# A four-layer convolution network on one core: another order of work between the layers, and the last warp's sums moved to TensorE

**Profile.** One profiled execution on the slowest core, in us unless ns is written; L12 is line 12 of the kernel. 1 busy time (PEld: TensorE's weight loads), 2 busy tenths in 40 slices (PEclk: granted clock), 3 DMA queues, 4 the chain that ended last, 5 costly groups with the idle time before them and its releaser, 6 DMA issues.

```text
span 4191.5 us, 97819 instructions
## 1 busy us (share of the span) xinstructions
PE 3220.0 (77%) x41448; PEld 2068.8 (49%) x41448; DVE 3108.6 (74%) x5290; ACT 1539.5 (37%) x2289; POOL 109.4 (3%) x285
## 2 busy tenths in 40 slices
PE   3699579977896779977797779967798779975107
PEld 1366236644464536644464545644465545653106
DVE  6600869968797769958797778958798687955992
ACT  1032146423552236413452236413453235514321
POOL 0000000000000000000000000000000000000000
PEclk9899689978898889978898789978899689987555
DMA  1000000110001000010001000010001000010000
GB/s 42 16 2 19 19 1 3 33 35 16 2 18 52 1 16 3 18 51 16 2 18 35 18 17 2 18 51 16 1 14 39 18 16 2 3 51 16 0 16 16
DMA packets 27071, 76.93 MB, mean 18 GB/s; under 512 B 5600, under 2 KB 23392, under 8 KB 23392
## 3 DMA queue, kind: packets, MB, share of 16 engines
q1 hardware_dynamic: 26592, 70.26, 5.3%
HBM read 41.34 MB, written 16.06 MB: 14 GB/s over the span
## 4 chain that ended last, share of the span: by engine, by line
DVE 45%; PE 30%; issue 16%; ACT 4%; DVEq 2%; DMA 2%; SPq 1%; POOL 0%; ACTq 0%; POOLq 0%
DVE arena_v L1636 13%; DVE xP L1442 10%; DVE arena_v L1628 8%; PE bank L545 7%; PE bank L726 3%; PE bank L809 3%; PE bank L667 2%; PE bank L835 2%; PE bank L819 2%; PE bank L637 2%; PE bank L766 2%; PE bank L906 2%; PE bank L684 1%; DVE h L1442 1%; DVE gmax L1596 1%
## 5 line engine op out<-in xcount | busy, mean ns | idle before, releaser
L1628 DVE TENSOR_TENSOR arena_v<-arena_v,hr_f 128x392 f32<-128x392 f32 x1600 | 863.1, 559 | 70.7 <-ACT arena_v L1185 43.6
L667 PE MATMUL bank<-S,w_qk 64*128 64x448 f16 x8400 | 816.1, 351 | 0.4 <-ACT qa L1130 0.4
L1636 DVE TENSOR_TENSOR arena_v<-arena_v 128x392 f32<-128x392 f32 x1280 | 714.6, 558 | 3.9
L667 PEld LDWEIGHTS bank<-S,w_qk 64*128 64x128 f16 x8400 | 402.3, 93 | 399.5 <-issue 5.7
L1442 DVE SCALAR_TENSOR_TENSOR xP<-S,w_w_l,xP 128x3136 f32<-128x3136 f32 x128 | 445.8, 3483 | 8.3 <-DVE arena_v L1847 0.9
L766 PE MATMUL bank<-h,w_off 64*128 64x385 f16 (+3 forms) x3456 | 315.9, 340 | 144.9 <-ACT off L1169 126.6
L684 PE MATMUL bank<-S,w_v 64*64 64x224 f16 x16800 | 420.9, 257 | 0.9 <-issue 0.9
L684 PEld LDWEIGHTS bank<-S,w_v 64*64 64x64 f16 x16800 | 406.4, 106 | 22.1 <-issue 21.5
L1181 ACT ACTIVATE arena_v<-off,hatk 128x392 f32<-128x392 f32 x640 | 335.0, 610 | 96.5 <-DVEq L1711 94.6
L766 PEld LDWEIGHTS bank<-h,w_off 64*128 64x128 f16 x3456 | 177.5, 98 | 277.5 <-issue 151.3
L1169 ACT ACTIVATE off<-bank,w_div 64x392 f32<-64x392 f32 x256 | 149.0, 582 | 347.1 <-PE bank L766 343.6
(11 more groups left out here) (209 smaller groups left out, 4181.8 us busy)
## 6 DMA issues: line engine op xcount, KB each, us to landing
arena_v<-heads SPq DMA_DIRECT2D x112, 224.0 KB, 4.0
h<-in_x SPq DMA_DIRECT2D x8, 1568.0 KB, 6.6
off<-xV SPq DMA_DIRECT2D x8, 1568.0 KB, 7.2
out<-off SPq DMA_DIRECT2D x8, 1568.0 KB, 5.2
heads<-qa SPq DMA_DIRECT2D x16, 196.0 KB, 2.2
hr_f<-in_off_l SPq DMA_DIRECT2D x1, 1152.0 KB, 5.5
p<-in_p_l SPq DMA_DIRECT2D x2, 112.0 KB, 2.8
w_w_l<-in_w_l SPq DMA_DIRECT2D x1, 192.0 KB, 2.4
```

The costliest lines, as they stand in the source:

```text
L667: last = mm(two[im], w_qk[ps, wl, t, :], st[ps, hl, RC * c + dy:RC * c + dy + RC, dx:dx + W], start=(t == 0 and n == 0), stop=(t == K5 * K ...
L1628: op((ky, kx, "m"), V.tensor_tensor(rc(out, W), rc(wx[:, kx, :], W), hr[:, r0 + ky:r0 + ky + SUBR, kx:kx + W], ALU.mult))
L1636: op((ky, kx), V.tensor_tensor(row, row, wtmps[:, kx % 2], ALU.add))
```

**Starting point.**

| | us |
|---|---|
| median of 3 runs (4186.31 to 4202.34) | 4197.12 |
| the profiled execution, its time | 4193.39 |
| the profiled execution, its span | 4191.5 |
| PE busy | 3220.0 (77%) |
| DVE busy | 3108.6 (74%) |
| ACT busy | 1539.5 (37%) |
| start of VectorE's first attention reciprocal (L1522) in two successive steps | 3226.04 and 3703.32 |
| 4110 to 4130: PE busy, and its granted clock | 19.97, clock 0.50 |

**Computes.**

```python
x = x + _L0_conv_ref(_gn(x), ...)   # a 1x3 conv, a gram of x with its shifts, and a 5x5 depthwise conv (t8)
x = x + _L1_conv_ref(_gn(x), ...)   # linear attention: 25-tap aggregated q, k, v; two sets of heads; a projection
x = x + _L2_conv_ref(_gn(x), ...)   # offsets from a 3x3 conv, then a warp:
    coords = offs + grid
    cy = jnp.clip(coords[..., 0], 0.0, H - 1)
    cx = jnp.clip(coords[..., 1], 0.0, W - 1)
    ...
    v_t = v_lt + fy * (v_rt - v_lt)
    v_b = v_lb + fy * (v_rb - v_lb)
    out = v_t + fx * (v_b - v_t)
x = x + _L3_conv_ref(_gn(x), ...)   # clustering by cosine similarity, and two 1x1 convs
```

**Patch.** In the head, TensorE, ScalarE and VectorE take up the end of layer 2 and the attention in another order: the second set of heads comes ahead of layer 3's means and of `att_base`; the first two parts of `l1_att` come ahead of `l3_dots` and of the norms, and the norms are spread two at a time over the other parts. `std` is split into `root` and `scaled`, and `scale_of` into `var_of` and `inverse_of`, so that the two parts can be called at different places. TensorE's `gn3` moves from the end of the body to the start of the next head. Around layer 0's output, VectorE takes `l0_add(p, 0)` ahead of the warp's first step, and two of the `l0_t8` taps behind it, ahead of the last part of `l0_add`. In the last pair's warp alone, `l2_step_summed` replaces `l2_step`: VectorE makes 25 products and 5 weighted rows a step in a ring of four buffers, and TensorE sums them in PSUM with 30 matmuls by the identity (`l2_sum`); VectorE adds the total to `x`.

```diff
+SUM_ITEMS = []
+for _ky in range(TAPS):
+    for _kx in range(TAPS):
+        SUM_ITEMS.append((_ky, _kx))
+        if _ky and _kx == 1:
+            SUM_ITEMS.append((_ky - 1, "y"))
+SUM_ITEMS.append((TAPS - 1, "y"))
...
+            def l2_sum(s):
+
+                for n, (ky, k) in enumerate(SUM_ITEMS):
+                    g = s * len(SUM_ITEMS) + n
+                    if g == 0:
+                        pe.wait_ge(pa.free.sem, pa.free.at(PAIRS - 1, PA_USES))
+                    pe.wait_ge(item_made.sem, item_made.at(0, g + 1))
+                    b = pa.banks[2 + s % 2] if k == "y" else pa.banks[ky % 2]
+                    first, end = (ky == 0, ky == TAPS - 1) if k == "y" else (k == 0, k == TAPS - 1)
+                    mm(b[:, 0:SUB], wt["ident"][:, :], wring[:, g % 4, :], start=first, stop=end)\
+                        .then_inc(item_summed.sem, 1)
...
             def head(p, v, u):
 
-                if v is not None:
+                if u is not None:
+                    gn3(u)
+                if p is not None:
+                    gn0(p)
+                if v is not None:
+                    heads(v, 1)
                     att_base(v, 0)
                     att_base(v, 1)
-                if p is not None:
-                    gn0(p)
-                if v is not None:
-                    heads(v, 1)
                 if u is not None:
                     l3_centres(u)
                 if v is not None:
...
                     att_base(v, 3)
                 if u is not None:
                     l3_through(u)
+                if v is not None:
+                    l1_att(v, 0, 2)
+                if u is not None:
                     l3_dots(u)
-                    for g in range(6):
+                    l3_norm(u, 0)
+                g = 1
+                for k in range(2, len(ATT)):
+                    if v is not None:
+                        l1_att(v, k, k + 1)
+                    if u is not None:
                         l3_norm(u, g)
-
-                def between(k):
-                    if u is not None and k >= 1:
-                        l3_norm(u, 5 + k)
-
-                if v is not None:
-                    l1_att(v, between)
-                elif u is not None:
-                    for k in range(len(ATT)):
-                        between(k)
-                if u is not None:
-                    for g in range(5 + len(ATT), 2 * NJ + 1):
+                        l3_norm(u, g + 1)
+                    g += 2
+                if u is not None:
+                    for g in range(g, 2 * NJ + 1):
                         l3_norm(u, g)
                 rounds = l0_convs(p) if p is not None else None
...
+                if p is not None:
+                    l0_turn_gram(p)
                 if v is not None:
                     l2_off(v, 0, 0)
-                if p is not None:
-                    l0_turn_gram(p)
-                if v is not None:
                     l2_off(v, 0, 1)
                 if p is not None:
                     l0_out(p, 0)
                     gn1(p)
                 if v is not None:
                     l2_off(v, 1, 1)
+                if v is not None and p is None:
+                    l2_sum(0)
+                    l2_sum(1)
...
                         l2_off(v, OFF_AT[c], 1)
-                if v is not None:
-                    gn3(v)
+                    if v is not None and p is None and c < NSUB - 1:
+                        l2_sum(c + 1) if c else None
                 if p is not None:
                     heads(p, 0)
...
             def head(p, v, u):
 
+                if u is not None:
+                    root(3, u)
+                if p is not None:
+                    root(0, p)
+                if u is not None:
+                    gn3(u)
+                if v is not None:
+                    heads(v, 1)
                 if p is not None:
                     gn0(p)
-                if v is not None:
-                    heads(v, 1)
                 if u is not None:
                     l3_centres(u)
...
+            def l2_step_summed(v, s):
+                r0 = ORDER[s] * SUBR
+                xs = xV[:, ORDER[s] * SUB:(ORDER[s] + 1) * SUB]
+                wy, wx = hat[:, s % 2, 0], hat[:, s % 2, 1]
+                dve.wait_ge(near_known.sem, near_known.at(v, s + 1))
+                settle(dve)
+                near = dve.value_load(gflag[0:1, s % 2:s % 2 + 1], min_val=0, max_val=1)
+                dve.wait_ge(hats.sem, hats.at(v, 2 * s + 2))
+                if s == 0:
+                    dve.wait_ge(edges.sem, edges.at(v, 3))
+                settle(dve)
+                base = s * len(SUM_ITEMS)
+                with dve.If(near):
+                    for n, (ky, k) in enumerate(SUM_ITEMS):
+                        g = base + n
+                        if g >= 4:
+                            dve.wait_ge(item_summed.sem, item_summed.at(0, g - 3))
+                        if k == "y":
+                            dve.wait_ge(item_summed.sem, item_summed.at(0, base + SUM_ITEMS.index((ky, TAPS - 1)) + 1))
+                            V.tensor_tensor(wring[:, g % 4, :], pa.banks[ky % 2][:, 0:SUB], wy[:, ky, :], ALU.mult)\
+                                .then_inc(item_made.sem, 1)
+                        else:
+                            V.tensor_tensor(rc(wring[:, g % 4, :], W), rc(wx[:, k, :], W),
+                                            hr[:, r0 + ky:r0 + ky + SUBR, k:k + W], ALU.mult).then_inc(item_made.sem, 1)
+                        if n == 20 and s + 1 < NSUB:
+                            peak(v, s + 1)
+                    dve.wait_ge(item_summed.sem, item_summed.at(0, base + len(SUM_ITEMS)))
+                    V.tensor_tensor(xs, pa.banks[2 + s % 2][:, 0:SUB], xs, ALU.add).then_inc(dve_v.sem, 1)
+                    tick(dve_v)
+                    dve.wait_ge(dve_v.sem, dve_v.at(v, links[dve_v]))
+                    settle(dve)
+                with dve.Else():
...
                 if u is not None:
                     gn3(u)
                 if v is not None:
+                    l1_kv(v, 1)
                     heads(v, 0)
                 if u is not None:
+                    var_of(VD, 3, u)
+                if p is not None:
+                    gn0(p)
+                if u is not None:
+                    inverse_of(3, dve_v, u)
+                if p is not None:
+                    inverse_of(0, dve_p, p)
+                if v is not None:
+                    heads(v, 1)
+                if u is not None:
                     l3_means(u)
-                if v is not None:
-                    l1_kv(v, 1)
-                if p is not None:
-                    gn0(p)
                 if v is not None:
                     att_base(v, 0)
                     att_base(v, 1)
                 if u is not None:
                     l3_centres(u)
-                if p is not None:
-                    l0_t8(p, 0, 1)
-                if v is not None:
-                    heads(v, 1)
+                if v is not None:
                     att_base(v, 2)
                     att_base(v, 3)
                 if u is not None:
                     l3_centre_norms(u)
                     l3_centres_scaled(u)
                 if p is not None:
+                    l0_t8(p, 0, 1)
+                if u is not None:
+                    l3_through(u)
+                if p is not None:
                     l0_t8(p, 1, 2)
-                if u is not None:
-                    l3_through(u)
-                if p is not None:
-                    l0_t8(p, 2, 3)
+                if v is not None:
+                    l1_att(v, 0, 2)
                 if u is not None:
                     l3_dots(u)
                 if v is not None:
-                    l1_att(v)
-                if p is not None:
-                    l0_t8(p, 3, 5)
+                    l1_att(v, 2, len(ATT))
+                if p is not None:
+                    l0_t8(p, 2, 5)
                 if u is not None:
                     l3_norms(u)
...
                 if v is not None:
                     l2_low(v, 1)
                 if p is not None:
-                    l0_t8(p, 17, T8_DVE)
+                    l0_t8(p, 15, 17)
+                if v is not None:
+                    peak(v, 0)
+                if p is not None:
+                    l0_t8(p, 17, 18)
+                    l0_add(p, 0)
+                if v is not None:
+                    (l2_step if p is not None else l2_step_summed)(v, 0)
+                if p is not None:
+                    l0_add(p, 1)
+                    l0_add(p, 2)
+                    l0_t8(p, 18, T8_DVE)
                     dve.sem_inc(t8_done.sem, 1)
-                if v is not None:
-                    peak(v, 0)
-                    l2_step(v, 0)
-                if p is not None:
-                    for r in range(len(BLOCKS)):
-                        l0_add(p, r)
```

(109 more changed lines are left out.)

25 lines of the change are left out of this document (10 added, 15 removed).

**Effect.** Run time went down by 3.0%.

The changed kernel takes 4069.46 us (median of 4 runs, 4063.06 to 4070.36), against 4193.26 us for the kernel before in the same series (4186.31 to 4202.34): the ratio is 0.9697, with a 95% interval of 0.9684 to 0.971. The profiled execution took 4069.27 us, its span is 4067.1 us.

What follows compares the result with a forecast made beforehand. In the first seven steps neither TensorE nor VectorE was taken as full; waits at their buffer hand-overs set the step. From 4197 us, less 150 for the heads, plus 10 for the last warp, about 4057 us; range 3990 to 4150.

Steps and rivals of the forecast that it cites:

- the part on the last warp: Last pair's warp, sums on TensorE: eight steps save 37 us, 34 come back, set at +10 us in all.
- two waits of VectorE: Heads, first seven steps: VectorE's waits of 18.3 and 14.1 us; the new order gives together some 150 us.
- a wait of 18.3 us before the first attention product: Attention: VectorE stands 18.3 us because TensorE has layer 3's dots and six norms ahead; products go first.
- The other wait, 14.1 us: Layer 0's output: VectorE stands 14.1 us for it; the new order fills this wait with taps.
- two thirds of the two waits: Heads: about two thirds of the 32.4 us of waits come back, 22 us a step.
- the 132 forecast: Heads: the six steps that have all three pairs gain 132 us, at 22 us a step.
- The first step with a pair in the attention, and the one behind the last load: Heads, the two steps without all three pairs: about 10 us gained in each.
- A step was put at 25 us: Last warp: thirty matmuls take 21.7 us at the upper clock, with some 3 us hand-over 25, against 29.6 before.
- 17 us twice: Last warp: sums of the third and fifth step queue behind the offsets, about 17 us each, 34 back.
- 37 saved and 34 lost: Last warp: eight shorter steps save 37 us; sums queued behind the offsets in two steps give 34 back.
- stretches at the lower clock: Last warp: the reason given for setting this part at +10 us beside 37 saved and 34 back.
- The strongest way to the other side: TensorE stays at the lower clock through the last warp, a step takes 47 us, heads give only 100: about 4270 us.

**Why the prediction came out right, and where it was wrong.**

The forecast was 4057 us, between 3990 and 4150; the change measures 4069.46 (0.9697 of the kernel before, 0.9684 to 0.971). The time is right, and so is most of the part on the last warp. The reason given for the heads, where TensorE and VectorE hand buffers to each other at the start of a step, is mostly wrong: 150 us were forecast from two waits of VectorE, and some 131 came, most of it from other parts of the change. That the two sums lie so close is luck.

**The main cause.** Two re-orderings let TensorE start earlier, each worth about 50 us. The prediction gave neither a term: it named taps only as filling for a wait, and the warp's end not at all.

- Two of VectorE's taps (passes of 3.5 us each for layer 0's 5x5 convolution) moved from ahead of layer 2's normalization to behind the work that feeds the offsets' convolution and layer 0's output. With only these taps put back the kernel took 4121.87 us, 52 more; each step was about 7 us longer. In a middle step TensorE's offsets' convolution started at 166.2 us of the step instead of 159.1, and the split into layer 1's halves came at 244.8 us instead of 237.7, at the same granted clock (0.98). VectorE does the same work in both; behind the normalization it waits for the offsets in any case, 4.1 us in the changed kernel and 11.1 with the taps put back.
- At the warp's end, TensorE's queue had a product on layer 3's statistics, which need the warp's last rows, ahead of the next pair's heads. With this order, and the later second set of heads, put back the kernel took 4118.48 us, 49 more: TensorE stood 9.4 to 9.9 us for that product at the end of each of the loop's first four turns; the second part of a loop step, which holds the warp, took 231.1 instead of 223.1 us, and over the seven steps these parts were 44 us longer. These moves were put back together, so the share of each is not shown.

By the start of the last normalization (3958.80 us in the changed kernel), which leaves the last stage's clock out, putting the five parts of the heads' order back one at a time gives back 52.2 us (taps), 52.2 (warp's end), 19.8 (attention), 4.8 (layer 0's additions) and -6.4 (gram's transposes), 122.6 in all. The change won 124.3 there, with the sums' 6.8 lost in it, so the heads won 131.1: about 8 us are in no part alone and stay open. The parts do not simply add, either: with the attention's order and layer 0's additions put back together this start came 44.3 us later, where the two alone give 24.6.

**The attention.** The prediction took a wait of 18.3 us before the first attention product for a main source of the gain. Two things were wrong. The wait was read from the one full step in which it was long. There the granted clock from 60 to 95 us of the step was 0.79; in the other five it was 0.99 to 1.00, and the wait 11.5 to 11.6 us, as in a middle step of the loop, 1795 to 2273 of the kernel before:

```profile
DVE qa L1552 <- PE bank L545: 11.6, 1, 11.6
```

And the wait moved in part: the changed kernel has 12.6 us of waits in the projections behind it, the kernel before 1.8 in such a step. Putting the old order back cost 23 us in all, 3 to 4 a step in the loop. With it put back, the granted clock of the stretch was 0.79 instead of 0.98, and the wait 18.4 us. In a run with layer 0's additions put back too, a turn of the loop at 0.79 had the same wait of 18.4 us and took 471.0 us; two turns at 0.99 were as short as with the change (460.9 and 461.2 against 460.7 and 460.0), the first of them with a wait of 11.7. So how much of the 23 us is the order and how much the clock, and whether the order brings the clock down, is not settled.

**Layer 0's output.** The other wait, 14.1 us, was to be filled with taps. It was filled, down to 5.5 us, but that gave next to nothing: with the old order there, the loop's steps were equally long (460.8 us), and the last normalization started 4.8 us later. VectorE now waits 4.1 us for the offsets instead. Here the failed step of the prediction is the sum: it counted two thirds of the two waits as time saved, 22 us a step. The six full steps gained 14.8 to 26.5 us, 116 in all against the 132 forecast, but filling a wait of 14 us gave nothing in the loop's turns, and two taps in front of the other engine's input, which neither of the two waits named, were worth 7 us a step.

**The first step, and the one after the last load.** The first step with a pair in the attention, and the one behind the last load, were set at 10 us each; the first gained 20.4, the other 1.7 up to the warp's first product (142.3 to 140.6).

**The last warp.** Here TensorE sums VectorE's products. The mechanism held, and the sizes nearly. A step was put at 25 us: from its first product to the next step's it took 25.6 to 27.1 where nothing held it up. The sums queued behind the offsets' convolution were to cost 17 us twice (the three durations given for it, 5.24, 3.57 and 6.37, add to 15.2): VectorE stood 15.5 us in the third step and 16.5 in the fifth, and 8.0 in the first, which was not counted. The net was put at 10 us lost, and the stretch grew from 237.5 to 247.5. But the terms, 37 saved and 34 lost, come to 3 us gained; the other 13 stood for stretches at the lower clock. In the trace they are mostly the first step's wait and slower sums: at a granted clock of 0.87 to 0.92 the sums of five steps took 21.2 to 22.4 us each, at 1.00 those of the other three 19.5. Without the sums the kernel took 4059.99 us, 9.5 less; with the convolution's second halves behind the sums 4029.61, 40 less. So sums that nothing holds up save 30 us. The trace shows the queue at work; the lines are VectorE's products and then TensorE in the third step:

```profile
3769.27 2.00 DVE L1703 TENSOR_TENSOR arena_v<-arena_v,hr_f 128x392 f32<-128x392 f32 x4 [0.38 <-issue]
3786.81 1.23 DVE L1703 TENSOR_TENSOR arena_v<-arena_v,hr_f 128x392 f32<-128x392 f32 x2 [15.53 <-PE bank L793]
```

```profile
3779.70 6.21 PE L778 MATMUL bank<-h,w_off 64*128 64x392 f16 x54 [7.94 <-ACT off L1200]
3785.84 4.55 PE L793 MATMUL bank<-arena_v,w_ident 128*128 128x392 f32 x13
```

Four products were ready at 3771.3, TensorE was idle for 7.94 us, and yet the sums waited until the convolution ahead of them in the queue had run. The Trainium skill, "TensorE: Matmul & The Clock Gate", section "Step-by-step: what each phase is for", says that TensorE may pull weight loads ahead, while the matmuls themselves stay in program order. The trace agrees: 15.53 us of VectorE's time for that order.

**The strongest way to the other side,** a last warp at the lower clock and some 4270 us, did not come about: in the eight stretches of the warp with sums the granted clock was 0.87 to 1.00, and a matmul of 392 columns took 0.67 us at 1.00 and 0.77 at 0.87.

**What to carry to other kernels.**

In an engine's queue, what the other engine's long work needs goes first, and filler that nobody waits for goes behind it: two taps moved past one normalization gave 52 us, filling a 14 us wait some 5. A product that waits for the end of another engine's long run must not stand ahead of ready work in an in-order queue; look at the first instruction behind each long idle stretch, and at what was ready then. Read a wait from several steps before it goes into a sum, and undo each part of a change singly before its gain is put down to a reason.

**What the runs showed of the hardware that was not expected.**

- The same code ran at different granted clocks, with nothing near it changed. In the last pair's norms the clock was 0.50 while TensorE was busy 41.82 of 43 us; with layer 0's additions in the old order, which that stage doesn't contain, it was 0.84, and the stage from the last normalization to the end took 92.2 instead of 108.3 us. Two further kernels with that order and the sums had 90.1 and 90.0 us there, the eight others 108.1 to 109.2. Within one execution, two turns of a loop differed by 10 us (471.0 and 460.9), at 0.79 and 0.99 in the attention's stretch. A difference of 10 to 20 us between kernels of this kind can be this alone.
- The turn of the loop shows as idle time without a releaser. In the changed kernel TensorE is idle so at each of the four turns, for 6.45 to 6.67 us. From 2196 to 2206, at a turn, and then at the same place behind the loop:

```profile
2204.13 1.01 PE L539 MATMUL bank<-mv,w_pair_avg 128*128 128x2 f32 x4 [6.47 <-issue]
```

```profile
3119.11 0.28 PE L539 MATMUL bank<-mv,w_pair_avg 128*128 128x2 f32 x2
```

Steps 3 to 6, which begin with such a turn, take 460.0 to 461.1 us; steps 2 and 7, which don't, 453.9 and 450.8. The kernel before had less of that difference (474.8 to 477.9 in all six).
